# A gated cross-attention and spiking feed-forward block on one core: four DMA issues per unit moved from the SyncE queue to the ScalarE queue

### What is the reference?

```python
def attn(x, c):                          # per batch, x and c are 128 x 256
    q, k, v = Wq @ x + bq, Wk @ c + bk, Wv @ c + bv
    q, k, v = rope(heads(q)), rope(heads(k)), heads(v)
    p = softmax(q @ k.T / 4)             # 8 heads, 256 x 256 each
    return Wo @ merge(p @ v) + bo
def ffn(x):
    h = square(relu(x @ W_fc.T))         # 256 -> 1024
    y = h @ W_proj.T                     # 1024 -> 256
    mem = 0; n = 0
    for _ in range(5):
        mem = 0.9 * mem + y - (mem > 1); n += mem > 1
    return n / 5
x = x + tanh(g_xattn) * attn(layernorm(x), ctx)
out = x + tanh(g_ffn) * ffn(layernorm(x))
```

### Which lines change?

The four moves `oc<-usb` of each unit leave SyncE's program and its table. ScalarE issues them in its own program right behind the copy of the second batch, under the same two waits.

```diff
-    "move_sums": [12], "move_v": [22], "put_sums": [40], "spread_sums": [44], "store": [63],
+    "move_sums": [12], "put_sums": [40], "spread_sums": [44], "store": [63],
...
-                    if u := due(i, s, -1, "move_v"):
-                        wait(sp, u_out, u.count(2, 2))
-                        wait(sp, on_done, u.count(1, 0))
-                        for j in range(4):
-                            sp.dma_start(oc[32 * j:32 * j + 32, :],
-                                         usb[32 * j:32 * j + D, :, :, :].rearrange("p g b t -> p (g b t)")
-                                         ).then_inc(oc_in, 16)
...
                 nc.scalar.activation(usb[:, :, b, :], u_bank[:, :].rearrange("p (g t) -> p g t", g=2),
                                      ACT.Copy).then_inc(u_out, 1)
+                if b == 1:
+                    move_values(u)
+
+            def move_values(u):
+                wait(act, u_out, u.count(2, 2))
+                wait(act, on_done, u.count(1, 0))
+                for j in range(4):
+                    act.dma_start(oc[32 * j:32 * j + 32, :],
+                                  usb[32 * j:32 * j + D, :, :, :].rearrange("p g b t -> p (g b t)")
+                                  ).then_inc(oc_in, 16)
```

### What did one profiled run look like?

How to read it: one execution, slowest core, us unless ns; L and a number is a source line. 1 busy time by engine, 2 the same in 40 slices (tenths; PEclk the granted TensorE clock), 3 DMA queues, 4 the chain that set the end, 5 groups by cost and what they waited for, 6 DMA issues and landing times.

```text
span 990.8 us, 21972 instructions
## 1 busy us (share of the span) xinstructions
PE 905.7 (91%) x7882; PEld 700.2 (71%) x7882; DVE 809.6 (82%) x1490; ACT 709.2 (72%) x1283; POOL 634.2 (64%) x390
## 2 busy tenths in 40 slices
PE   1758999999999999999999999999999999999986
PEld 1334677777777777777777777777777777788766
DVE  4699788888988888889888888898888889887533
ACT  2246777787778777878787777787777878787753
POOL 1535676776777767667767776677676767762342
PEclk9778999999999999999999999999999999999999
DMA  5424444443444444434444443444444444434110
GB/s 151 113 66 120 118 123 120 112 109 106 111 130 119 106 122 113 105 103 119 131 108 112 123 114 97 109 123 118 111 123 112 104 106 115 131 84 104 53 38 22
DMA packets 168642, 106.57 MB, mean 108 GB/s; under 512 B 25590, under 2 KB 160086, under 8 KB 168534
## 3 DMA queue, kind: packets, MB, share of 16 engines
q1 hardware_dynamic: 168534, 105.17, 40.8%
HBM read 36.11 MB, written 8.91 MB: 45 GB/s over the span
## 4 chain that ended last, share of the span: by engine, by line
DVE 31%; POOL 20%; PE 18%; issue 15%; ACT 9%; SPq 3%; DMA 1%; ACTq 0%; POOLq 0%; DVEq 0%
DVE cnt L626 12%; DVE mx L667 11%; POOL scaled L261 9%; POOL qk L270 6%; PE u_bank L859 4%; POOL hid_lo L401 4%; PE max L826 3%; PE score L842 3%; PE y_bank L895 3%; ACT qk L482 2%; DVE st L599 2%; ACT xn_hi L473 2%; ACT xh L515 2%; ACT probs L533 2%; ACT hid_hi L460 1%
## 5 line engine op out<-in xcount | busy, mean ns | idle before, releaser
L667 DVE TENSOR_REDUCE mx<-max 128x2 f32<-128x512 f32 x512 | 331.9, 683 | 38.0 <-PE max L826 35.8
L533 ACT ACTIVATE probs<-score 128x512 f32<-128x512 f32 x512 | 290.0, 595 | 99.7 <-PE score L842 92.7
L401 POOL TENSOR_TENSOR hid_lo<-hidden,hid_hi 128x512 fp32r<-128x512 f32 x128 | 201.1, 1571 | 168.9 <-ACT hid_hi L460 165.7
L826 PE MATMUL max<-stack 96*128 96x256 bf16 x1024 | 198.5, 282 | 32.6 <-DVE mx L667 29.2
L842 PE MATMUL score<-stack 99*128 99x256 bf16 x1024 | 176.9, 275 | 1.5 <-DMA stack<-mparts 1.5
L895 PE MATMUL y_bank<-wproj_hi,hid_hi 128*128 128x256 f32 x512 | 169.2, 331 | 0.0
L261 POOL TENSOR_TENSOR scaled<-qk,cos_sb 64x1024 f32<-64x1024 f32 x31 | 105.0, 3386 | 70.9 <-ACT qk L478 70.9
L826 PEld LDWEIGHTS max<-stack 96*128 96x128 bf16 x1024 | 74.1, 99 | 100.7 <-DVE mx L667 61.9
L626 DVE SCALAR_TENSOR_TENSOR cnt<-y_sb,cnt 128x512 f32<-128x512 f32 x128 | 143.3, 1120 | 0.5
L895 PE MATMUL y_bank<-wproj_hi,hid_lo 128*128 128x256 f32 x512 | 143.7, 281 | 0.0
L895 PE MATMUL y_bank<-wproj_lo,hid_hi 128*128 128x256 f32 x512 | 143.3, 280 | 0.0
(11 more groups left out here) (97 smaller groups left out, 1832.5 us busy)
## 6 DMA issues: line engine op xcount, KB each, us to landing
stack<-parts SPq DMA_DIRECT2D x384, 128.0 KB, 2.5
xa<-in_x SPq DMA_DIRECT2D x32, 256.0 KB, 3.0
ca<-in_ctx SPq DMA_DIRECT2D x32, 256.0 KB, 3.0
xr<-in_x SPq DMA_DIRECT2D x32, 256.0 KB, 2.9
oc<-usb SPq DMA_DIRECT2D x128, 64.0 KB, 2.5
rec<-scratch SPq DMA_DIRECT2D x128, 64.0 KB, 2.2
out<-fo SPq DMA_DIRECT2D x32, 256.0 KB, 2.3
sums<-usb SPq DMA_DIRECT2D x128, 4.0 KB, 2.1
```

The source lines that it names most:

```text
L401: nc.gpsimd.tensor_tensor(hid_lo[:, f, :, :], hid[f % 2], hid_hi[:, f, :, :].bitcast(F32), ALU.subtract).then_inc(lo_done, 1)
L533: nc.scalar.activation(probs[:, n % 8, :, :], score_bank[n % 2][:, :].rearrange("p (n t) -> p n t", n=2), ACT.Exp, scale=1.0 / D ** 0.5).t ...
L667: nc.vector.tensor_reduce(mx[u.par][:, :, n // H, n % H], max_bank[n % 2][:, :].rearrange("p (n t) -> p n t", n=2), AX.X, ALU.max, negate= ...
L826: last = nc.tensor.matmul(max_bank[n % 2][:, half * T:(half + 1) * T], q[0:KROWS, half * 128:half * 128 + 128], k[0:KROWS, :], start=True, ...
```

### What were the times without the change?

| | |
|---|---|
| time, median of 3 runs | 993.16 us (989.56 to 993.3) |
| the profiled execution | 992.65 us, span 990.8 us |
| busy: TensorE, VectorE, ScalarE, GpSimd | 905.7, 809.6, 709.2, 634.2 us |
| chain that ended last, by engine | VectorE 31%, GpSimd 20%, TensorE 18%, issue 15%, ScalarE 9%, SyncE queue 3% |
| issue to landing of an `oc` move | 2.5 us |
| DMA engines' mean busy share, hardware queue | 40.8% |

### Did it help?

The edit cost 5.0% of the run time.

The changed kernel takes 1042.19 us (median of 5 runs, 1041.11 to 1043.89) where the kernel before took 993.16 us; the ratio is 1.050, with an interval of 1.0484 to 1.0517. It is 49 us slower, 10 us beyond the upper end of the range and over twice the 19 us forecast. The two profiled executions, of 1043.78 and 992.65 us, lie 51 us apart.

A forecast was written before the change was run, and what follows sets the result against it. The prediction took each 28.5 us unit to be bound by the chain from ScalarE's xh to VectorE's xl. A delay of 0.6 us over 32 units, 19 us, took 993 us to 1012 us, range 993 to 1032.

The forecast's parts named there:

- The main cause: ScalarE behind the second usb copy: it cannot compute during four issues, about 2.4 us; late xh makes every unit longer.
- SyncE's relief: SyncE's queue without the four moves: oc landing earlier brings nothing, as the product reading it also needs the later rec.
- The cost of an issue: On ScalarE as on SyncE, 595 ns each, about 2.4 us for four; the copy to vp starts 1.95 us late.
- How much the waits swallow: ScalarE before xh: waits of 0.94 and 0.63 us take up lateness; xh 0.4 to 1.0 us late, likeliest 0.6.
- The step that failed: Sum over the whole run: xh's delay of 0.6 us in each of 32 units gives 19 us.
- The way to the other side: ScalarE's issues cost 0.4 us or less, vp about 1.2 us late, waits swallow it, 993 us; within 0.5%: 0.16.

### Why was the prediction wrong?

**The main cause, as foreseen.** The kernel is slower because ScalarE, while it issues the four moves, stands still 2.64 us behind the second copy from PSUM in a usual unit (0.46 us before). With 2.9 us of spare copies in that place and all moves left on SyncE, the kernel took 1034.85 us against 992.74 before, 42 of the 49 us that the change cost. With the moves left out of the kernel altogether it took 990.74 us, so SyncE's relief was worth about 2 us, close to the nothing that I had put it at.

**The cost of an issue: right for the usual issue.** I took 0.6 us from SyncE's queue, 2.4 us for four, and the copy to vp, the next instruction on ScalarE, 1.95 us late. It was 0.615 us, 2.51 us for four, and vp 2.19 us late. The Trainium skill says in "DMA: Bandwidth & Descriptors", section "Issuing engines are not separate DMA queues", that issuing on several engines saves only the time on the sequencer and that this is usually small against the DMA. Here an issue of 0.615 us stands beside 3.3 us to the landing, and yet this time was what counted, as it had moved from a queue with time to spare to a computing engine.

**How much the waits swallow: right in kind, 0.88 us at xh against 0.6 forecast, and within the 0.4 to 1.0 given.** Each unit becomes longer by what ScalarE's copy xh, which VectorE waits for, comes later. Two waits of 0.94 and 0.63 us in ScalarE's rows before would swallow 1.57 us, less what TensorE loses by standing still. They swallowed 1.31 us, with four issues as with three: with four, TensorE stood still 1.07 us for the third exponential, its transposition for xh came late, and ScalarE waited 0.27 us for it. Over 26 steady units 0.88 us is 23 us of the steady loss.

**The step that failed: the sum was 32 times the delay of xh, and nothing else.** It left out three things, in the trace 10, 10 and 9 us.

- VectorE's third threshold step of the spiking neuron waits for GpSimd. It ends 0.55 us after GpSimd's subtraction, in the kernel before and in every changed one, and this started 0.40 us later against VectorE, since ahead of ScalarE's copy for it two exponentials waited 0.43 us for a score, where they had not waited before. The step takes 2.55 us instead of 2.16, 0.39 us a unit, 10 us in the steady units. With that copy alone put 0.4 us later in the kernel before, and xh on time, a unit took 28.77 us instead of 28.50 and the kernel 999.0 us instead of 992.7; it was 0.27 us and not 0.39, as a later threshold step became 0.1 us shorter. With the subtraction taken earlier in the changed kernel the time stayed, at 1042.26 us: the long step became 0.51 us shorter, but two others, which met GpSimd's next instructions, grew by 0.48 us. The Trainium skill, "SBUF — State Buffer", section "Who interferes with whom", has it that a VectorE instruction with two inputs in SBUF contends with a GpSimd instruction that reads SBUF, and that the order of issue decides which of the two blocks. The traces agree: where the subtraction began first, VectorE's step ended 0.55 us after it, wherever that began, and where the subtraction was moved earlier and began inside a step of VectorE, the subtraction took 2.41 us instead of 2.14.
- The pipeline's filling and draining: five units took 10 us more, 2 us each and not 0.6. With the spare copies in the place of the issues they took 8 us more. What sets the length of these units was not tried, so the cause of this part stays open.
- Disturbances, 9 us in the one trace. The middle of the kernel with spare copies has none of them, and it took 1034.85 against 1042.19 us. In eleven units the four issues took up to 3.5 us instead of 2.5, and here each tenth came out again in full at xh (vp 0.50 us later, xh 0.50 us later; 1.03 and 1.03), as nothing was left to swallow it. Long issues are not new: in the kernel before, 10 of SyncE's 128 took over 0.8 us, up to 1.80 us, and the seven of them that fell into units of 28.5 us left these at 28.5 us. On ScalarE's queue it was 13 of 128, up to 1.57 us. The row that I took the 0.6 us from gave this maximum, and I put the tail at nothing. In two units TensorE's granted clock fell too, in one of them to 0.53 over a stretch of 3.5 us, which cost about 1.6 us each.

**The way to the other side: not taken.** I had said that the time would stay at 993 us if an issue cost 0.4 us or less. It cost 0.6 us, and yet there is a way to stay there, by the place of the issues. With three issues on ScalarE in a block the kernel took 1017.14 us, with the same three set apart among ScalarE's waits 991.67 us, at the same 0.6 us each. Within a block the cost counts all the same: 24 us for three issues, 49 us for four.

### What carries over to other kernels?

Before DMA issues go to a computing engine, add up that engine's waits between the place and the next instruction on the critical path, and put single issues ahead of waits or behind computations that are already handed on, and not in a block behind a wait for the engine's own last result. When an engine slips by some tenths, look at what runs beside it on other engines, GpSimd and VectorE above all, as the slip is passed on in new meetings. A tightly packed loop that has used up its slack passes on later disturbances in full, as this one did, so the sum over the steady units is likely too low; look at the maxima in the rows and not only at the medians.

### What did the runs show of the hardware?

ScalarE's queue runs ahead of its engine: with two exponentials still running until 507.85, the issue behind them in the program was done at 507.32. I had written that ScalarE cannot compute while it issues. In the changed kernel it did stand idle (2.64 us before vp), since the block waits for the usb copy to end and all computations stand behind it; in the kernel with the issues set apart it computed while one was under way.

An issue's time varies, and no run settles by what. Usual is 0.58 to 0.62 us; the longest was 1.57 us on ScalarE's queue in the changed kernel, and 1.80 us on SyncE's in the kernel before, where SyncE issues all of these moves. While ScalarE's four took 3.46 us, one on SyncE's queue beside them took 1.77 us, where it takes 0.43 us in another unit (both from the changed kernel, SyncE's timeline):

```profile
349.31 1.77 SPq L326 DMA_DIRECT2D ca<-in_ctx  x1
```

```profile
560.57 0.43 SPq L326 DMA_DIRECT2D ca<-in_ctx  x1
```

In the kernel before, TensorE's granted clock was 1.0 (the 2.4 GHz level) through the whole middle of the run. In the changed one it fell twice in the middle, each time after an issue of ScalarE had been long and TensorE had stood still 1.7 us for an exponential instead of 1.07. Waits of 2.0 and 2.1 us in other units were not followed by a fall, while with the subtraction moved earlier the one fall in the middle came with a wait of 2.1 us, so what decides it stays open. TensorE's row, and busy times by stretch around it (columns: stretch, its length, then busy time and instructions of PE, PEld, DVE, ACT, POOL, granted clock, DMA share, GB/s):

```profile
321.26 0.39 PE L845 MATMUL score<-stack 99*128 99x256 bf16 x2 [1.71 <-ACT probs L526]
```

```profile
290.00:318.00 28.00, 26.15 (x235) 20.27 (x236) 24.15 (x45) 21.73 (x40) 18.48 (x12) 1.00 0.39 101
...
322.00:325.50 3.50, 3.50 (x19) 3.10 (x18) 2.14 (x5) 1.72 (x3) 2.13 (x1) 0.53 0.29 75
```

A granted clock of 0.53 means that nearly the whole stretch was at the lower level, 1.2 GHz. The unit took 32.02 us: 29.78, 0.64 for the longer issues, and 1.6 for the clock. In the kernel with spare copies, where that wait is 1.07 us in every unit of the middle, the clock did not fall there.
